# First loads on one queue with two chunks under way, attention one chunk later, ten warm-up matmuls

## The edit

The first weight chunk leaves the ScalarE queue for the SyncE queue, behind its x chunk. For chunks 0 to 5 x goes ahead of the weights, and from chunk 2 on SyncE waits until the weights of the chunk two places before have landed. ScalarE and VectorE take x ahead of the weights in chunks 1 to 5. The packed conditioning inputs are loaded behind chunk 2, the small tables behind unit 4. The attention's steps come one chunk or unit later, and ten 438-column warm-up matmuls stand where eight were.

```diff
--- before.py
+++ after.py
@@ -62,9 +62,9 @@
 CP_END = CP_B0 + 2
 
 
-PE_HIDDEN1, PE_HIDDEN2, PE_LOGITS, PE_TRANSPOSE, PE_SPREAD = 1, 2, 3, 6, 8
-ACT_GELU1, ACT_GELU2, ACT_EXP = 4, 5, 7
-DVE_MAX, DVE_NORM, DVE_DIAGONAL, DVE_COPIES = 6, 7, 8, 10
+PE_HIDDEN1, PE_HIDDEN2, PE_LOGITS, PE_TRANSPOSE, PE_SPREAD = 2, 3, 4, 7, 9
+ACT_GELU1, ACT_GELU2, ACT_EXP = 5, 6, 8
+DVE_MAX, DVE_NORM, DVE_DIAGONAL, DVE_COPIES = 7, 8, 9, 10
 PROD_HOME = 6
 
 
@@ -76,10 +76,10 @@
 
 AHEAD = [None, [3, 3, 4, 4, 4, 5, 5, 6], [6, 6, 7, 7, 7, 7, 7, 7], [7, 7, 7, 7, 7, 7, 7, 7]]
 
-SMALL_AFTER, KERN_AFTER = 3, 7
+PACK_AFTER, SMALL_AFTER, KERN_AFTER = 2, 4, 7
 LORA_AFTER, BIAS_AFTER = 10, 12
 RES_AFTER = [14, 15, 22, 29, 39]
-WARM_SMALL, WARM_UP = 4, 8
+WARM_SMALL, WARM_UP = 4, 10
 
 
 SPREAD0_AT, LOW_AT, HWT_AT, MIX0_AT = 3, 5, 9, [11, 12, 13, 14]
@@ -288,12 +288,15 @@
                              x_rows[:, :, BASE[n]:BASE[n] + NOUT[n]].rearrange("b p n -> p b n")).then_inc(res_in[n % 2], 16)
 
             for u in range(U0):
-                if 1 <= u < SINGLES:
+                if u < SINGLES:
+                    if u >= 2:
+                        sp.wait_ge(w_one_in[u - 2], 16)
+                    load_x(u)
                     sp.dma_start(w_land(u), rows_of(w_tiles[0], u)).then_inc(w_one_in[u], 16)
-                if u >= SINGLES:
+                else:
                     load_pair(chunks_of(u)[0] // 2)
-                load_x(u)
-                if u == 1:
+                    load_x(u)
+                if u == PACK_AFTER:
                     sp.dma_start(pack[:, :], cond_pack).then_inc(pack_in, 16)
                 if u == SMALL_AFTER:
                     sp.dma_start(b2_bc[:, :], b2.partition_broadcast(BATCH)).then_inc(small_in, 16)
@@ -395,8 +398,6 @@
                     nc.scalar.activation(product(k)[:, b * CH:(b + 1) * CH], kern[:, k, :], ACT.Copy,
                                          scale=att_bc[:, b * KERN + k:b * KERN + k + 1]).then_inc(prod_done, 1)
 
-            act.dma_start(w_land(0), rows_of(w_tiles[0], 0)).then_inc(w_one_in[0], 16)
-
             for u in range(U0):
                 if u == ACT_GELU1:
                     gelu(0)
@@ -405,8 +406,10 @@
                 if u == ACT_EXP:
                     act.wait_ge(att_dve, 1)
                     nc.scalar.activation(lg[:, :], lg[:, :], ACT.Exp).then_inc(att_act, 1)
+                if 1 <= u < SINGLES:
+                    hi_x(u)
                 hi_w(u)
-                if u >= 1:
+                if u >= SINGLES:
                     hi_x(u)
             for i in range(PAIRS, EARLY):
                 hi_w(unit(2 * i))
@@ -644,8 +647,10 @@
                     add_pair(chunks_of(u)[0] // 2)
                 if u == 0:
                     lo_x(0)
+                if 1 <= u < SINGLES:
+                    lo_x(u)
                 lo_w(u)
-                if u >= 1:
+                if u >= SINGLES:
                     lo_x(u)
                 if u < SINGLES and u % 2:
                     add_pair(u // 2)
```

## What the kernel has to compute

```python
# x: (32, 128, 2048); cond: (32, 128); all float32
h = gelu(cond @ W0 + b0); h = gelu(h @ W1 + b1)
att = softmax(h @ W2 + b2)                              # (32, 8)
agg_w = einsum('bk,koi->boi', att, weight)              # a 128x128 kernel for each batch
agg_b = att @ bias_k
y = einsum('boi,bih->boh', agg_w, x) + agg_b[:, :, None]
base = einsum('bsd,od->bso', y, W_base) + b_base        # 2048 -> 2048
w = sparsemax(einsum('bsd,ed->bse', y, W_router) + b_router)
low = einsum('bsd,edr->bser', y, lora_A)
out = x + base + einsum('bser,bse,ero->bso', low, w, lora_B)
```

## Where the time went without the edit

| | before |
|---|---|
| median of 3 runs | 238.95 us (238.61 to 239.84) |
| profiled execution | 239.08 us |
| its span, slowest core (core 7) | 237.3 us |
| spans of the 8 cores | 233.2 to 237.3 us |
| TensorE busy | 226.1 us (95%) |
| VectorE busy | 147.3 us (62%) |
| ScalarE busy | 74.4 us (31%) |
| loads and stores | 33.43 MB, mean 141 GB/s |

### Profiler output for the unedited kernel

How to read it: one execution, slowest core, us unless ns; L and a number is a source line. 1 busy time by engine, 2 the same in 40 slices (tenths; PEclk the granted TensorE clock), 3 DMA queues, 4 the chain that set the end, 5 groups by cost and what they waited for, 6 DMA issues and landing times.

```text
span 237.3 us, 2818 instructions; the slowest of 8 cores (233.2 to 237.3 us)
## 1 busy us (share of the span) xinstructions
PE 226.1 (95%) x1129; PEld 210.6 (89%) x1129; DVE 147.3 (62%) x199; ACT 74.4 (31%) x116; POOL 1.2 (0%) x15
## 2 busy tenths in 40 slices
PE   8999999999999997999999999999999999999960
PEld 7888889999999996999999999999999999999940
DVE  3579997769988989927965683557514946111120
ACT  3577569962019034113411240141105000000000
POOL 1000000000000000000000000000000000000000
PEclk9999999999999999999999999999999999999996
DMA  6799999920899120595776223452270060101102
GB/s 163 198 287 329 322 304 305 312 97 0 216 278 324 42 78 29 142 287 173 154 167 185 100 75 116 121 142 75 78 223 2 0 149 4 38 8 33 38 16 23
DMA packets 19573, 33.43 MB, mean 141 GB/s; under 512 B 1504, under 2 KB 17128, under 8 KB 19304
## 3 DMA queue, kind: packets, MB, share of 16 engines
q1 hardware_dynamic: 17688, 30.61, 43.9%
q10 hardware_dynamic: 1872, 2.63, 3.9%
HBM read 29.05 MB, written 4.19 MB: 140 GB/s over the span
## 4 chain that ended last, share of the span: by engine, by line
PE 57%; DMA 10%; SPq 9%; DVE 8%; ACT 7%; issue 4%; ACTq 0%; DVEq 0%
PE ps L714 19%; PE ps L715 19%; PE ps L716 19%; DMA w_first<-in_w_tiles 10%; SPq L271 5%; ACT res L395 3%; ACT w_hi L336 2%; SPq L279 2%; DVE acc L484 2%; SPq L292 1%; DVE res L624 1%; DVE u_lo L457 1%; DVE res L544 1%; DVE res L615 1%; DVE w_lo L457 1%
## 5 line engine op out<-in xcount | busy, mean ns | idle before, releaser
L714 PE MATMUL ps<-w_hi,x_hi 128*128 128x436 f32 (+1 forms) x316 | 115.0, 364 | 2.0 <-ACT wsum_bc L336 1.4
L715 PE MATMUL ps<-w_lo,x_hi 128*128 128x436 f32 (+1 forms) x316 | 114.3, 362 | 0.0
L716 PE MATMUL ps<-w_hi,x_lo 128*128 128x436 f32 (+1 forms) x316 | 114.2, 361 | 0.0
L714 PEld LDWEIGHTS ps<-w_hi,x_hi 128*128 128x128 f32 x316 | 59.6, 188 | 6.4 <-issue 3.0
L716 PEld LDWEIGHTS ps<-w_hi,x_lo 128*128 128x128 f32 x316 | 59.5, 188 | 3.5
L715 PEld LDWEIGHTS ps<-w_lo,x_hi 128*128 128x128 f32 x316 | 59.5, 188 | 3.3
L336 ACT ACTIVATE w_hi<-w_raw 128x872 fp32r<-128x872 f32 (+1 forms) x33 | 30.2, 933 | 68.2 <-DMA w_raw<-in_w_tiles 37.6
L484 DVE TENSOR_TENSOR acc<-acc,w_raw 128x872 f32<-128x872 f32 (+1 forms) x29 | 30.8, 1061 | 13.7 <-DMA w_raw<-in_w_tiles 13.7
L457 DVE TENSOR_TENSOR w_lo<-w_raw,w_hi 128x872 fp32r<-128x872 f32 (+1 forms) x33 | 35.0, 1061 | 5.5 <-ACT w_hi L336 5.5
L457 DVE TENSOR_TENSOR u_lo<-ps,u_hi 128x876 fp32r<-128x876 f32 (+2 forms) x12 | 10.6, 911 | 26.1 <-ACT u_hi L336 26.1
L624 DVE TENSOR_TENSOR res<-ps,res 128x436 f32<-128x436 f32 (+3 forms) x21 | 11.3, 559 | 22.9 <-PE ps L716 22.4
(11 more groups left out here) (100 smaller groups left out, 121.8 us busy)
## 6 DMA issues: line engine op xcount, KB each, us to landing
w_raw<-in_w_tiles SPq DMA_DIRECT2D x21, 436.0 KB, 6.1
w_raw<-in_w_tiles SPq DMA_DIRECT2D x12, 438.0 KB, 13.7
res<-in_x_rows SPq DMA_DIRECT2D x3, 872.0 KB, 7.0
x_raw<-in_x_t SPq DMA_DIRECT2D x5, 512.0 KB, 12.9
x_raw<-in_x_t SPq DMA_DIRECT2D x6, 256.0 KB, 7.3
out<-res SPq DMA_DIRECT2D x7, 218.0 KB, 3.7
w_first<-in_w_tiles SPq DMA_DIRECT2D x3, 436.0 KB, 9.5
res<-in_w_tiles SPq DMA_DIRECT2D x5, 219.0 KB, 7.0
```

The source lines that it names most:

```text
L714: mm(dst, a_hi, m_hi, start=start, stop=False)
L715: mm(dst, a_hi, m_lo, start=False, stop=False)
L716: return mm(dst, a_lo, m_hi, start=False, stop=stop)
```

## Forecast, written ahead of the run

TensorE was taken as nearly unbroken (226.1 of 237.3 us), with later idle time set by a load chain. 0 to -0.5 us from the dip and 0 to +0.7 us from later pairs gave 239.0 us, no change, range 236.9 to 241.0.

## On the chip

Run time went up by 1.1%.

The changed kernel takes 241.38 us (240.79 to 241.83, 4 runs) against 238.78 us for the kernel before (237.69 to 239.84, 4 runs). The ratio is 1.0113, 95% interval 1.0081 to 1.0145: it is slower, by 1.1 per cent. In many executions further down (in the last comparison, 4 of 11 of the kernel before and all 22 of the other three kernels) pairs of cores were granted only 0.81 to 0.88 of the clock and took about 15 us longer or more, so kernels are compared there by the spans of the cores whose clock was 0.975 or over, here called undisturbed.

A forecast was written before the change was run, and what follows sets the result against it.

The forecast's parts named there:

- its dip is about as deep as the limit, so the slowest core should lose about nothing: Early loads: the limit allows 216 GB/s to about 11 us, the core's dip was 169; 0 to -0.5 us from the dip.
- 0 to +0.7 us from pairs issued some 3 us later: Paired loads behind the limited chunks: issued some 3 us later, they add 0 to 0.7 us to the end.
- The two warm-ups "eat" what the head gains: Kernel start: two 0.4 us matmuls push the first chunk from 4.92 to about 5.6 us, cancelling chunk 1's 0.5 to 1 us.
- The forecast's way to slower: Load queue runs dry behind the limit and small tables; ninth weight pair lands 1.5 us later, end about 240.6 us.
- idle time in the head only eats the idle time near 94 us: TensorE: a head quicker there alone only lengthens the later idle time, 1.73 us at 93.28 us, which hangs on the loads.

The follow-up runs named there:

- the last comparison: Changed kernel, it without the limit, and it with weights before x in chunks 2 to 5, beside the kernel before: mean spans 236.56, 234.85, 236.06 and 234.36 us.
- the first comparison: The changed kernel against the kernel before, 4 runs each: 241.38 us against 238.78 us, ratio 1.0113.
- its second trace: The unaltered changed kernel traced again, on one chip with the kernel before and two variants; mean span of undisturbed cores 236.56 us against 234.36 us.

## Review

### Why the prediction was wrong

The main cause of the 1.1 per cent is the limit of two chunks under way, as it sits in this kernel. Taken out of the changed kernel, and nothing else, it brought the mean span of the cores that were granted 0.975 of the clock or more (called undisturbed below), all on one chip, from 236.56 ± 0.32 us to 234.85 ± 0.19 us, where the kernel before has 234.36 ± 0.12 us. It starves the load queue, TensorE then stands 2.1 us instead of 0.2 us before chunk 6, and on some cores the granted clock falls to half behind that. In the traces of the first comparison chunk 6 starts 1.5 us later than before in the mean of the eight cores, and their mean span is 1.6 us longer.

The forecast was 239.0 us and no change; 241.38 us was measured.

- **The step that failed: "its dip is about as deep as the limit, so the slowest core should lose about nothing".** The forecast set the bandwidth that the limit allows, 216 GB/s, against the 169 GB/s that the slowest core had moved from 8.6 to 11.4 us before, and took the loss as nothing. Its first half, the limit, was near: the 216 GB/s are two chunks of 475 KB in 4.4 us (221 GB/s, as a KB of the profile is 1,024 bytes and a GB 10^9), and on core 1 of the changed kernel a round took 4.2 to 5.1 us. Chunks 0, 2 and 4 started at 0.74, 4.92 and 9.56 us and chunks 3 and 5 at 6.56 and 11.62 us, the last round with 1.2 us in which SyncE issued the small tables. Two chunks in 4.85 us, the mean of the last two rounds, are 201 GB/s; 197 were measured from 8 to 16 us in the mean of the cores. TensorE eats a chunk in 12 matmuls of 0.2 us, 2.4 us, that is 203 GB/s. The supply therefore just matched the use, and the head start that the queue had built in the kernel before (284 GB/s) was gone when the loads in pairs began with chunks 6 and 7, which need twice the bytes to be whole. The Trainium skill, "DMA: Bandwidth & Descriptors", section "Anatomy of one DMA — SWDGE (gpsimd) path", gives each DMA of the GpSimd path about 2.0 us of fixed cost, mostly completion latency. The loads here are issued by SyncE and no run splits their time; a load of 219 KB took 3.74 us from issue to landing with two chunks under way, and all of that counts when the next issue waits for it.
- **Its second half compared with the wrong stretch.** The 169 GB/s between 8.6 and 11.4 us was core 7's, and only core 1 had a like dip (117 GB/s from 10 to 12 us). Six of the eight cores had 284 to 321 GB/s from 8 to 16 us before, and core 7 itself was back at 318 GB/s from 14 us on. A limit acts on all eight cores, and it acted until 16 us, not 11: the last limited chunk is issued at 11.6 us and the pairs behind it need time to fill the queue. The deficit at 16 us is 0.71 MB; at the 302 GB/s that the changed kernel moved from 16 to 40 us that is 2.4 us.
- **The term "0 to +0.7 us from pairs issued some 3 us later" was mis-sized.** The lateness was right (13.04 against 10.14 us for the x pair of chunk 6 on core 1), its price wasn't: 1.9 us more idle time before chunk 6 in the mean of the cores. Where the clock fell behind that, the fall added about 1.5 us (6.5 us for chunks 6 and 7 on cores 1 and 5, 5.0 us on core 0), and that price was in no term of the sum. The Trainium skill, "TensorE: Matmul & The Clock Gate", section "HAM oscillation — how this bites in real kernels", tells of a kernel whose DMA waits between tiles let the array start the next tile at its lower clock. The trace agrees that the clock falls behind such a wait, but not that the tile starts low: behind 3.23 us of idle time chunk 6 started at 25.7 us at full clock, and the granted clock was 0.50 from some 27.1 to 30.5 us.
- **The two warm-ups "eat" what the head gains: they did not.** On the slowest core the first chunk starts at 5.6 us, as said, but before, four of the eight cores had waited for it until 6.3 to 6.9 us, and there the warm-ups only fill idle time: in the mean the first chunk starts at 5.4 us instead of 5.8 us. Ten warm-ups alone changed the mean span by -0.3 ± 0.4 us and the later attention by 0.0 ± 0.4 us.
- **The forecast's way to slower, the chain from the ninth weight pair through the kernel products and the mixed kernels to the loads behind them, moved further than it said, and was not what set the end of the slowest core.** On core 1 the pair was taken 3.5 us later and the mixed kernels came 3.5 us later (the forecast said 1.5 us and 240.6 us). There the chain that ended last runs from chunk 6 on through TensorE itself. The idea that idle time in the head only eats the idle time near 94 us did not hold: the latter stayed (1.43 us in the mean against 1.13 us). Six of the eight cores had only 0.73 or 0.74 us of it before, the least that any undisturbed core showed in any traced kernel, so there was next to nothing to eat; the forecast had read it on core 7, which had 1.73 us.

What stays open: without the limit the changed kernel is still 0.5 ± 0.2 us over the kernel before, and no part was isolated for it (the first chunk's load on SyncE's queue, x ahead of the weights, the later pack and tables). On another chip, which granted nearly all cores only 0.95 to 0.98 of the clock, the kernel without the limit took 242.82 us and one with the limit and the new load order, but the old attention and eight warm-ups, 243.22 us; their ratios to the kernel before overlap (1.0008 to 1.0049 and 1.0025 to 1.0074), so there the times don't show the limit's cost. And the limit alone, in the order of before, cost 0.0 ± 0.4 us, though it too moved only 234 GB/s from 8 to 16 us and had 1.0 us of idle time before chunk 6. Its one trace explains part of that: all idle time of TensorE from the warm-ups to 40 us was only 0.3 us more than before, where the changed kernel had 1.1 us more, and no core's clock fell to half. There the first weights still go by ScalarE's queue, x of the chunk waited for may still be under way, and pack and tables are issued earlier; its granted clock was also 0.995 in the mean against 0.993, worth 0.5 us by proportion. That the loss sets in only once the supply falls to what TensorE uses is argued from the numbers and not shown.

### What to carry to other kernels

A limit on loads under way is a limit on bandwidth: bytes under way divided by the measured time from issue to landing, issue included (here 201 GB/s worked out and 197 measured). Hold it against what the consumer uses and against what the queue does without it, on every core and not on the slowest one, and ask when the head start is needed: here it was the first paired chunk, 10 us behind the limit. If early loads must be favoured, the runs suggest ordering them and not holding back the rest once the first ones have landed; that variant was not run. And an idle time that shall take up a loss has to be read on every core, less the part that no run gets rid of: here 0.73 of the 1.13 us.

### What the runs showed of the hardware that was not expected

- A stall of 2 to 3 us can cost more than itself: behind 3.23 and 2.14 us on cores 1 and 5 of the changed kernel, behind 2.26 us on core 5 in its second trace, and behind 2.34 us on core 4 of the kernel before, the granted clock fell to 0.50, 0.7 to 1.4 us after TensorE had started again at full clock. Other cores stood 2.6 and 2.7 us and kept 1.00, so the length of the stall alone does not decide it.
- Chips differ more than the kernels do: the kernel before took 237.6 us on one (median of the seven executions in which all cores were granted 0.98 or more), and 242.0 us on another where nearly all cores were granted 0.95 to 0.98 of the clock.
